# Moving the next batch's first norms into the last stage of this batch

## The chip, the cores and the metric

The kernel runs on one core of a Trainium2 chip. The metric is the device time of one execution in microseconds (us), the lower the better. The engines are named as in the profile: PE is TensorE (PEld its weight loads), DVE is VectorE, ACT is ScalarE, POOL is GpSimd, SP is SyncE, which only issues DMAs here.

## The reference

The input x is 4 batches of 96 channels over 48 x 48 positions, float32. Two residual layers follow one another, each on a group norm of its input:

```
x = x + layer0(gn(x))      # gn: 32 groups of 3 channels, mean and variance over channels and positions
x = x + layer1(gn(x))

layer0(v):  unit = v / max(norm(v over channels), 1e-12)
            sims = unit . unit at the 13 x 13 positions around each;  keep the 8 largest
            agg  = softmax(those 8) . v at the 8 positions
            enh  = agg + layernorm(v over channels, eps 1e-5) * ln_w + ln_b
            out  = enh + w2 . relu(w1 . enh + b1) + b2
layer1(v):  xi, z = split(in_proj . v)              # 192 channels each
            xi = silu(depthwise 3x3(xi));  four directional state-space scans with 16 states -> ys
            u  = layernorm(ys over 192 channels) * g + b, times z
            t  = relu(bn(c1 . u)); t = relu(bn(depthwise 3x3(t))); t = c3 . t      # 384 channels between
            out = t + t * sigmoid(se2 . relu(se1 . mean(t)))
```

"First norms" means the front of layer 0: the group norm of x, the unit vectors, and the layer norm over channels. They need only x, and nothing of the batch before.

## The kernel before

A plane is one tensor of one batch, channels on partitions, 2304 positions in the free dimension. Each engine runs its own instruction stream with a loop over the four batches (`Fori`). The order inside a stream is written out by hand, and streams meet by semaphores that are waited for with counts. `Signal.at(b, k)` is the count of the k-th event of batch b.

PSUM has 8 banks of 512 float32 columns. `plane(...)` on PE (matmuls at line 746) makes one plane product in six columns of 384, column c in bank c: each (weights, plane) pair is one matmul for each column, which the profile shows as two instructions, since the data are float32. With `halves` it raises its semaphore after columns 2 and 5 and may wait ahead of columns 0 and 3.

A batch goes through these stages:

- First norms. SP loads x to `X0` (line 365) and the masks (line 366) once the batch before no longer needs the room. DVE makes statistics (L1038, L1040), PE averages over groups (L767, L769) with DVE steps between, ACT takes the root (L508), DVE scales x to `XG` (L1052). ACT squares `XG` (L518), PE sums the squares over channels (a plane in banks 0 to 5), ACT takes Ln and Exp (-0.5 x) of it (`inverse_root`, L512, L514), PE makes the channel means, DVE subtracts them (`DD`, L1059) and makes the unit vectors `XN` (L1064), ACT squares `DD` (L522), PE makes the variances, ACT again Ln and Exp, and DVE scales `DD` to `XL` (L1067). All of these planes lie in the `work` buffer.
- 18 tiles of the window attention. POOL copies a tile's queries and keys (L417, L420), PE makes the scores (L793, L797), DVE finds the 8 largest (L1081, L1083), ACT negates the maximum (L532) and takes Exp three times (L536, L541, L545), and so on. Then come the two small matrix products and layer 1's front.
- The scans, the longest stage. PE, DVE, ACT and POOL all take part.
- The last stage. PE sums the scan outputs (`ys_psum`), ACT copies them out (L691, L693), PE makes the means and variances over 192 channels, with DVE's subtractions (L1235, L1236) and ACT's squares (L695, L697) between; ACT takes Ln and Exp of the variances (L512, L514 again), DVE scales (L1241), PE makes the two z planes and DVE gates with them (L1246). PE then makes three planes of c1; ACT evicts each in two halves into a padded image (L704). DVE does the depthwise convolution of two of the three images (L1135, L1138), PE that of the third as nine diagonal matmuls for each column (`taps`). ACT applies Relu (L708, L712), PE makes c3, ACT evicts it with its sum (L715), and the small SE products follow (PE L993, L996, ACT L718 to L723). DVE makes the output (L1254, L1256) and ACT issues its DMA (L725).

On each engine the first norms of a batch stand at the head of the loop body. ACT waits for the output to be ready before it issues its DMA and branches back:

```
alone(act, (out_ready, out_ready.at(b)))
act.dma_start(out[bass.ds(b * C, C), :], u(OUT, L, C)).then_inc(stored.sem, 16)
```

Of the kernel before, what the change touches and what calls it, by code (L numbers as in the profile page):

```python
# [28 lines left out]
BATCH, C, H, W = 4, 96, 48, 48  # L29
L = H * W  # L30
# [5 lines left out]
CH = ROWS * W  # L36
# [77 lines left out]


def build(nc, x, pack, back, xpw, masks, maskq, sels, out):
# [3 lines left out]
    with ExitStack() as ctx:  # L120
# [88 lines left out]
        XG, XN, XL, SQ, NR, DD = (k * L for k in range(6))  # L209
# [9 lines left out]
        def tb(name, t, rows=128):  # L219
# [4 lines left out]
        X0 = XS[0][0:C, :]  # L224
# [28 lines left out]
        MIX = [4 * L, 3 * L, 2 * L]  # L253
        T3, OUT = 0, L
# [4 lines left out]
        x_free = sig("x_plane_free")  # L259
        x_in, mask_in, xpw_in, stored = (sig(n) for n in ("x_in", "masks_in", "xpw_in", "stored"))  # L260
        gn_stat, gn_mv, gn_mean, gn_mg, gn_dev, gn_vc, gn_var, gn_std, gn_rstd, xg_ready = (
            sig(n, p) for n, p in (("gn_stats", 2 * NCH), ("gn_channel", 2), ("gn_mean", 2), ("gn_mean_sb", 2),
                                   ("gn_dev", 2), ("gn_second", 2), ("gn_var", 2), ("gn_std", 2),
                                   ("gn_rstd", 2), ("gn_out", 2)))
        sq_ready, ssq_ready, nrm_ln, nrm_inv, xn_ready = (sig(n) for n in (
            "squares", "norm2_psum", "norm_ln", "norm_inv", "unit_vectors"))
        mu_ready, dev_ready, dsq_ready, lvar_ready, lvar_ln, linv, lnorm = (sig(n) for n in (
            "ln0_mean", "ln0_dev", "ln0_dev2", "ln0_var", "ln0_var_ln", "ln0_inv", "ln0_scaled"))
# [73 lines left out]

        LOADS = 4 * 16
# [13 lines left out]
        def _(sp):  # L357
# [3 lines left out]
            sp.dma_start(BK[:, :], back).then_inc(loaded.sem, 16)  # L361
            with sp.Fori(0, BATCH) as b:

                alone(sp, (x_free, x_free.at(b)))
                sp.dma_start(X0, x[bass.ds(b * C, C), :]).then_inc(x_in.sem, 16)
                sp.dma_start(MK, masks).then_inc(mask_in.sem, 16)
# [30 lines left out]
                sp.wait_ge(ys_psum.sem, ys_psum.at(b))  # L397
                sp.sem_inc(x_free.sem, 1)
# [4 lines left out]
        def _(pool):  # L403

            pool.sem_inc(x_free.sem, 1)
            pool.sem_inc(stored.sem, 16)
            pool.sem_inc(ready.sem, 1)
            with pool.Fori(0, BATCH) as b:

                xn_img, xg_img = image(u(XN, L, C)), image(u(XG, L, C))  # L410
# [84 lines left out]
        def _(act):  # L495
# [8 lines left out]

            with act.Fori(0, BATCH) as b:
                def group_norm(l):
                    act.wait_ge(gn_var.sem, gn_var.at(b, l + 1))
                    f(small(STD), PS[0:C, 7, 1:2], ACT.Sqrt, bias=small(EPS5)).then_inc(gn_std.sem, 1)  # L508

                def inverse_root(dst, src, bias, ln, done):  # L510

                    f(chunked(dst), src, ACT.Ln, bias=bias).then_inc(ln.sem, 1)  # L512
                    act.wait_ge(ln.sem, ln.at(b))
                    f(dst, dst, ACT.Exp, scale=-0.5).then_inc(done.sem, 1)  # L514

                group_norm(0)
                act.wait_ge(xg_ready.sem, xg_ready.at(b, 1))
                f(u(SQ, L, C), u(XG, L, C), ACT.Square).then_inc(sq_ready.sem, 1)  # L518
                act.wait_ge(ssq_ready.sem, ssq_ready.at(b))
                inverse_root(u(NR, L, C), ps6(C), small(LEAST), nrm_ln, nrm_inv)  # L520
                act.wait_ge(dev_ready.sem, dev_ready.at(b))
                f(u(SQ, L, C), u(DD, L, C), ACT.Square).then_inc(dsq_ready.sem, 1)  # L522
                act.wait_ge(lvar_ready.sem, lvar_ready.at(b))
                act.wait_ge(xn_ready.sem, xn_ready.at(b))
                inverse_root(u(NR, L, C), ps6(C), small(EPS5), lvar_ln, linv)


# [30 lines left out]
                group_norm(1)  # L558
# [140 lines left out]
                inverse_root(u(SD), ps6(128), small(EPS5, 128), yvar_ln, yinv)  # L699
                act.wait_ge(pad2_zero.sem, pad2_zero.at(b))  # L700
                for k in range(3):
                    for h in range(2):
                        act.wait_ge(c1_psum.sem, c1_psum.at(b, 2 * k + h + 1))
                        f(interior(u(PAD2[k], PADN))[:, 3 * h:3 * h + 3], ps_rows(128)[:, 3 * h:3 * h + 3],  # L704
                          ACT.Relu, bias=small(B1C + k, 128), scale=small(S1 + k, 128)).then_inc(c1_pad.sem, 1)
# [23 lines left out]
        def _(pe):  # L729
# [5 lines left out]
            def plane(lhs_rhs, rows, done, lo=0, halves=None):  # L735


                for c in range(NCH):
                    if halves is not None and c % 3 == 0:
                        if c == 3:  # L740
                            last.then_inc(done.sem, 1)
                        if halves:
                            signal, count = halves[c // 3]
                            pe.wait_ge(signal.sem, count)
                    for k, (lhs, rhs) in enumerate(lhs_rhs):
                        last = mm(PS[lo:lo + rows, c, 0:CH], lhs, rhs(c), start=(k == 0),  # L746
                                  stop=(k == len(lhs_rhs) - 1))
                last.then_inc(done.sem, 1)
# [14 lines left out]

            with pe.Fori(0, BATCH) as b:
                def group_norm(l):
                    pe.wait_ge(gn_mv.sem, gn_mv.at(b, l + 1))
                    mm(PS[0:C, 7, 0:1], w("gmean", C), small(MV), start=True, stop=True).then_inc(gn_mean.sem, 1)  # L767
                    pe.wait_ge(gn_vc.sem, gn_vc.at(b, l + 1))
                    mm(PS[0:C, 7, 1:2], w("gmean", C), small(VC), start=True, stop=True).then_inc(gn_var.sem, 1)  # L769

                group_norm(0)
                pe.wait_ge(sq_ready.sem, sq_ready.at(b))
                plane([(w("sum96", C), cut(u(SQ, L, C)))], C, ssq_ready)
                pe.wait_ge(nrm_ln.sem, nrm_ln.at(b))
                plane([(w("mean96", C), cut(u(XG, L, C)))], C, mu_ready)
                pe.wait_ge(dsq_ready.sem, dsq_ready.at(b))
                plane([(w("mean96", C), cut(u(SQ, L, C)))], C, lvar_ready)


                xn_img = image(u(XN, L, C))  # L780
                pe.wait_ge(mask_in.sem, b * 16 + 16)
# [70 lines left out]
                for k in range(2):  # L852
                    plane([(w("w1", C, k * C, C), cut(u(XL, L, C)))], C, hid_psum,
                          halves=[(hid_ready, hid_ready.at(b, h + 1)) for h in range(2)] if k else ())
# [4 lines left out]
                group_norm(1)  # L859
# [116 lines left out]
                plane([(w("mean192"), cut(u(SA))), (w("mean192"), cut(u(SBQ)))], 128, yvar_psum)  # L976
                pe.wait_ge(yvar_ln.sem, yvar_ln.at(b))
# [3 lines left out]
                plane([(w("z_b", C), cut(u(ZG, L, C)))], 64, z_psum)  # L981
                pe.wait_ge(u_ready.sem, u_ready.at(b, 2))
                for k in range(3):
                    plane([(wb("c1a", 128, k * 128, 128), cut(u(YA))),
                           (wb("c1bm", 128, k * 128, 128), cut(u(YB)))], 128, c1_psum,
                          halves=[(c1_pad, c1_pad.at(b, 2 * k + h - 1)) for h in range(2)] if k else ())
                pe.wait_ge(c1_pad.sem, c1_pad.at(b))
                pe.wait_ge(bdiag.sem, bdiag.at(b))
                plane(taps(u(PAD2[2], PADN), u(BDIAG, 9 * 128)), 128, c2_psum, halves=())
# [11 lines left out]
        def _(dve):  # L1001
# [32 lines left out]
            with dve.Fori(0, BATCH) as b:  # L1034
                def group_norm(l, src, dst):
# [355 lines left out]
```

## Time and profile before

| what | value |
|---|---|
| median of 3 runs | 5653.98 us (5653.42 to 5655.51) |
| profiled execution | 5637.09 us, of which the span is 5635.3 us |
| busy share of the span: DVE, PE, POOL, ACT | 82%, 70%, 69%, 62% |
| mean granted PE clock | 0.892 of full speed |

The span runs from the first to the last instruction of the profiled execution. An engine is busy while it executes; waits, branches and DMA issues are not counted. The granted clock is what the throttle allowed PE, with 1.00 for full speed. A timeline row has the start, the busy time, engine, line and operation, `out<-in` by the program's names, and in brackets how long the engine was idle before and what ended that. The chain of waits is followed back from the last instruction; "issue" in it is time in which an engine waited for nothing that the profile shows.

### The profile page before, as it was taken

The page shows a single profiled execution, that of the slowest core. Times are in us where ns is not written, and L with a number is a line of the kernel's source. Part 1 is how long each engine was busy: PE and PEld are TensorE (multiplying, and loading weights), DVE is VectorE, ACT ScalarE, POOL GpSimd, SP SyncE. Part 2 cuts the span into 40 slices and gives each one's busy share as a digit, 9 for nine tenths or more (in the row PEclk, how much of TensorE's full clock was granted, in tenths as well). Part 3 has the DMA queues.
Part 4 walks back from the last instruction along what each step waited for, and adds up shares of the span by engine and source line. Part 5 has one row for each costly group of instructions (what it writes and reads, how often), then busy time and mean ns, then how long its engine had stood idle before and what let it go on. Part 6 is the DMA issues. An engine that isn't in the chain of part 4 may idle for free.

```text
span 5635.3 us, 52661 instructions
## 1 busy us (share of the span) xinstructions
PE 3916.7 (70%) x12696; PEld 1865.5 (33%) x12696; DVE 4635.3 (82%) x3901; ACT 3475.3 (62%) x3784; POOL 3869.0 (69%) x2948
## 2 busy tenths in 40 slices
PE   7766666667876666666787666666678766666667
PEld 4322222224532222222453222222245322222324
DVE  4599999984459999998445999999844599999984
ACT  4577777742457777774245777777424577777742
POOL 2299989870229998987022999898702399989870
PEclk9898989899789898989978989898997898989899
DMA  0122212110012112211001212221100121212210
GB/s 23 44 65 65 65 62 68 62 45 9 7 44 68 62 65 65 65 62 45 9 7 44 68 62 65 64 66 62 45 13 4 47 65 62 67 63 65 65 42 7
DMA packets 108686, 279.09 MB, mean 50 GB/s; under 512 B 21892, under 2 KB 21892, under 8 KB 107236
## 3 DMA queue, kind: packets, MB, share of 16 engines
q1 hardware_dynamic: 107908, 271.91, 15.8%
q10 hardware_dynamic: 448, 3.54, 0.2%
q8 instruction: 114, 1.87, 0.1%
q14 instruction: 216, 1.77, 0.1%
HBM read 262.39 MB, written 5.90 MB: 48 GB/s over the span
## 4 chain that ended last, share of the span: by engine, by line
DVE 34%; issue 31%; PE 28%; ACT 4%; POOL 2%; DVEq 1%; DMA 0%; ACTq 0%; POOLq 0%; SPq 0%
PE psum L746 14%; DVE work L1210 14%; DVE psum L1196 9%; PE psum L936 5%; DVE work L1157 3%; DVE work L1172 2%; PE psum L809 2%; DVE work L1220 1%; POOL work L456 1%; PE psum L918 1%; PE psum L793 1%; PE psum L901 1%; PE psum L880 1%; PE psum L828 1%; PE psum L873 1%
## 5 line engine op out<-in xcount | busy, mean ns | idle before, releaser
L456 POOL TENSOR_TENSOR work<-work 128x768 f32<-128x768 f32 x1152 | 2149.7, 1872 | 55.6 <-ACT work L665 55.6
L936 PE MATMUL psum<-work,packed_weights 128*128 128x512 f32 (+1 forms) x4608 | 1922.6, 545 | 94.1 <-DVE work L1181 46.9
L918 PE MATMUL psum<-b_c_split_rows,state_selectors 96*128 96x512 bf16 x3312 | 896.2, 356 | 1327.0 <-DVE work L1210 1253.7
L656 ACT ACTIVATE work<-work,neg_a 128x768 f32<-128x768 f32 x1152 | 1026.0, 930 | 1016.2 <-PE psum L936 1013.0
L1210 DVE TENSOR_TENSOR_SCAN work<-work,small,psum 128x768 f32<-128x768 f32 x768 | 1388.4, 1808 | 43.2 <-DVE psum L1196 1.9
L475 POOL TENSOR_TENSOR work<-work,c_rows_spread 128x768 f32<-128x768 f32 x648 | 1176.5, 1816 | 117.2 <-DVE work L1210 113.8
L936 PEld LDWEIGHTS psum<-work,packed_weights 128*128 128x128 f32 x4608 | 883.0, 213 | 929.1 <-issue 814.6
L1196 DVE TENSOR_TENSOR psum<-work,psum 128x768 f32<-128x768 f32 x1152 | 1083.5, 941 | 45.1 <-POOL work L456 38.8
L665 ACT ACTIVATE work<-work,small,neg_a 128x768 f32<-128x768 f32 x1152 | 1077.6, 1017 | 6.0 <-POOL small L469 2.3
L918 PEld LDWEIGHTS psum<-b_c_split_rows,state_selectors 96*128 96x128 bf16 x3312 | 222.7, 102 | 1947.1 <-DVE work L1210 1688.2
L1210 DVE TENSOR_TENSOR_SCAN work<-work,psum 128x768 f32<-128x768 f32 x384 | 671.1, 1748 | 7.5 <-ACT work L656 1.8
L1220 DVE TENSOR_TENSOR work<-work,psum 128x768 f32<-128x768 f32 x504 | 475.5, 943 | 0.0
L746 PE MATMUL psum<-work,packed_weights 96*96 96x384 f32 (+3 forms) x720 | 311.7, 600 | 126.3 <-ACT work L697 29.4
L417 POOL COPY work<-work 96x128 f32<-96x128 f32 x72 | 20.7, 287 | 541.6 <-DVE work L1064 541.6
L438 POOL TENSOR_TENSOR work<-work 128x768 f32<-128x768 f32 x72 | 130.6, 1814 | 291.3 <-ACT work L611 291.3
L469 POOL COPY small<-work 128x1 f32<-128x1 f32 x768 | 162.8, 212 | 227.6 <-DVE work L1210 227.0
L746 PE MATMUL psum<-work 128*128 128x384 f32 x864 | 280.8, 486 | 10.5 <-ACT work L704 5.6
L1138 DVE SCALAR_TENSOR_TENSOR work<-work,packed_weights 128x2304 f32<-128x2304 f32 x96 | 251.4, 2619 | 3.4
L746 PEld LDWEIGHTS psum<-work,packed_weights 96*96 96x96 f32 (+3 forms) x720 | 151.8, 216 | 282.9 <-issue 136.3
L430 POOL TENSOR_TENSOR work<-work 128x560 f32<-128x560 f32 x72 | 98.5, 1368 | 197.4 <-ACT work L545 197.2
L746 PEld LDWEIGHTS psum<-work 128*128 128x128 f32 x864 | 162.5, 189 | 128.8 <-ACT work L704 8.1
L665 ACT ACT_TABLE_LOAD x148 | 189.9, 1283 | 20.0 <-DVE work L1172 17.4
(140 smaller groups left out, 3741.6 us busy)
## 6 DMA issues: line engine op xcount, KB each, us to landing
c_rows_spread<-c_rows SPq DMA_DIRECT2D x1296, 192.0 KB, 3.3
b_c_split_rows<-work SPq DMA_DIRECT2D x48, 144.0 KB, 3.6
scan_input<-in_x SPq DMA_DIRECT2D x4, 864.0 KB, 6.4
out<-work ACTq DMA_DIRECT2D x4, 864.0 KB, 4.9
c_rows<-dt_and_c_rows SPq DMA_DIRECT2D x4, 576.0 KB, 5.0
work<-in_xpw SPq DMA_DIRECT2D x4, 258.0 KB, 2.7
packed_weights<-in_pack SPq DMA_DIRECT2D x1, 979.5 KB
b_c_split_rows<-in_masks SPq DMA_DIRECT2D x4, 236.2 KB
```

Source lines behind the costliest of these rows:

```text
L456: nc.gpsimd.tensor_tensor(ring(G, t), ring(G, t), u(UX[r % 2], PC), ALU.mult)\
L475: nc.gpsimd.tensor_tensor(ring(A, t), ring(G, t), CR[:, k * PC:(k + 1) * PC], ALU.mult)\
L656: f(ring(A, t), u(DL[r % 2], PC), ACT.Exp, scale=NA[:, k:k + 1]).then_inc(a_ready.sem, 1)
L665: f(ring(G, t), u(CS[r % 2], PC), ACT.Sigmoid, scale=NA[:, k:k + 1], bias=small(LNC, 128))\
L746: last = mm(PS[lo:lo + rows, c, 0:CH], lhs, rhs(c), start=(k == 0), stop=(k == len(lhs_rhs) - 1))
L918: last = mm(PS[:, bank + c0 // 512, 0:cw], spread, PBC[:, 2 * which + s, at + c0:at + c0 + cw], start=True, stop=True)
L936: last = mm(PS[:, Y_BANK + c0 // 512, 0:cw], ident, ring(A, t)[:, c0:c0 + cw], start=(n == 0), stop=(n == NSTATE - 1), skip_group_check=True)
L1138: v.scalar_tensor_tensor(out=image(acc), in0=src, scalar=wk, in1=image(acc), op0=ALU.mult, op1=ALU.add)\
L1157: v.scalar_tensor_tensor(out=u(TL, PC), in0=u(TL, PC), scalar=LOG_MARGIN, in1=u(TW, PC), op0=ALU.add, op1=ALU.min).then_inc(sp_log1p.sem, 1)
L1196: v.tensor_tensor(vk, ring(G, t), vk, ALU.mult).then_inc(v_ready.sem, 1)
L1210: v.tensor_tensor_scan(hk, dk, wk, CARRY[:, n:n + 1] if i > 0 else 0.0, ALU.mult, ALU.add)\
L1220: v.tensor_tensor(ak, gk, two_banks(C_BANK), ALU.mult).then_inc(ch_dve.sem, 1)
```

## The change

The norms leave the head of the loop. For the first batch they run ahead of the loop, on every engine. For batch b + 1 they run inside the last stage of batch b; the last batch too does this, for a plane past the end (x is padded with a copy of the first batch), which nothing uses. `Signal.after(b, k)` counts events for it.

- SP loads the next x and masks at the end of the body, behind the same wait for `ys_psum`, with no wait for `x_free`, which is gone. The wait for the stored output moves from the unit vectors to the first write of `X1`.
- The planes move: `XG`, `XN` to `XS[1]`, `XS[2]`, `DD` to `RD`, `SQ`, `NR` to `CR`, `XL`, `NL` to parts of `work` that the last stage no longer uses.
- PE makes the means, sums of squares and variances a column at a time, in banks 6 and 7 in turn (`small_bank`). A column from the third on waits until the reader of the column two before it is done. Columns stand between those of the c1 planes and of the taps plane (`between`).
- ACT reads each column with its own Ln, between its evictions. Two Exps of a whole plane (`inverses`) follow the last variance Ln, ahead of the Relus of L708. The root of the first group norm is Ln and Exp instead of Sqrt and a reciprocal.
- DVE subtracts means a column at a time ahead of its first depthwise convolution. It makes unit vectors and `XL` behind the second.
- With `halves`, `plane` raises its first semaphore from the matmul of column 2 as before, whatever stands between.

```diff
 # PE
+            def mean_columns(b, c):
+                pe.wait_ge(xg_ready.sem, xg_ready.after(b, 1))
+                if c >= 2:
+                    pe.wait_ge(dev_ready.sem, dev_ready.after(b, c - 1))
+                mm(small_bank(c), w("mean96", C), columns_of(XG, c), start=True, stop=True).then_inc(mu_ready.sem, 1)
+            def square_columns(b, c):
+                pe.wait_ge(sq_ready.sem, sq_ready.after(b))
+                if c < 2:
+                    pe.wait_ge(dev_ready.sem, dev_ready.after(b, 5 + c))
+                else:
+                    pe.wait_ge(nrm_ln.sem, nrm_ln.after(b, c - 1))
+                mm(small_bank(c), w("sum96", C), columns_of(SQ, c), start=True, stop=True).then_inc(ssq_ready.sem, 1)
+            def var_columns(b, c):
+                pe.wait_ge(dsq_ready.sem, dsq_ready.after(b))
+                if c < 2:
+                    pe.wait_ge(nrm_ln.sem, nrm_ln.after(b, 5 + c))
+                else:
+                    pe.wait_ge(lvar_ln.sem, lvar_ln.after(b, c - 1))
+                mm(small_bank(c), w("mean96", C), columns_of(SQ, c), start=True, stop=True).then_inc(lvar_ready.sem, 1)
...
                 plane([(w("mean192"), cut(u(SA))), (w("mean192"), cut(u(SBQ)))], 128, yvar_psum)
+                norm_mean(gn_mv.after(b, 1))
+                norm_var(gn_vc.after(b, 1))
                 pe.wait_ge(yvar_ln.sem, yvar_ln.at(b))
...
                 plane([(w("z_b", C), cut(u(ZG, L, C)))], 64, z_psum)
+                mean_columns(b, 0)
+                mean_columns(b, 1)
                 pe.wait_ge(u_ready.sem, u_ready.at(b, 2))
+                def between_c1(k):
+                    def step(c):
+                        if k == 0 and 1 <= c <= 4:
+                            mean_columns(b, c + 1)
+                        if k == 0 and c == 5:
+                            square_columns(b, 0)
+                        if k == 1 and c <= 4:
+                            square_columns(b, c + 1)
+                    return step
+                def between_taps(c):
+                    if c < 3:
+                        var_columns(b, 2 * c)
+                        var_columns(b, 2 * c + 1)
 # ACT
-                inverse_root(u(SD), ps6(128), small(EPS5, 128), yvar_ln, yinv)
+                f(chunked(u(SD)), ps6(128), ACT.Ln, bias=small(EPS5, 128)).then_inc(yvar_ln.sem, 1)
+                first_norm_ln(b)
+                act.wait_ge(yvar_ln.sem, yvar_ln.at(b))
+                f(u(SD), u(SD), ACT.Exp, scale=-0.5).then_inc(yinv.sem, 1)
+                first_norm_scale(b)
+                squares(b)
                 act.wait_ge(pad2_zero.sem, pad2_zero.at(b))
...
+                padded(0, 0)
+                padded(0, 1)
+                norm_ln(b, 0)
+                norm_ln(b, 1)
+                norm_ln(b, 2)
+                padded(1, 0)
+                norm_ln(b, 3)
+                norm_ln(b, 4)
+                padded(1, 1)
+                norm_ln(b, 5)
+                dev_squares(b)
+                padded(2, 0)
+                padded(2, 1)
+                for c in range(NCH):
+                    var_ln(b, c)
+                inverses(b)
 # DVE
                 v.tensor_tensor(chunked(u(YB, L, 64)), chunked(u(YB, L, 64)), ps6(64), ALU.subtract)\
                     .then_inc(yd_ready.sem, 1)
+                next_stats(b)
+                next_groups(b)
                 dve.wait_ge(yinv.sem, yinv.at(b))
...
+                    if k == 0:
+                        next_norm(b)
+                for c in range(NCH):
+                    next_dev(b, c)
                 for k in range(2):
                     dve.wait_ge(c1_pad.sem, c1_pad.at(b, 2 * k + 2))
                     depthwise(u(MIX[k]), u(PAD2[k], PADN), w("c2w", 128, 9 * k, 9), 8 * k, btap, bconv)
+                next_unit(b)
+                next_local(b)
 # SP
-                sp.wait_ge(ys_psum.sem, ys_psum.at(b))
-                sp.sem_inc(x_free.sem, 1)
+                alone(sp, (ys_psum, ys_psum.at(b)))
+                sp.dma_start(X0, x[bass.ds(b * C + C, C), :]).then_inc(x_in.sem, 16)
+                sp.dma_start(MK, masks).then_inc(mask_in.sem, 16)
```

`padded(k, h)` is the old eviction of half h of c1 plane k (L704). `norm_ln`, `var_ln` are an Ln of 96 x 384 from PSUM; `squares`, `dev_squares` the old plane-wide Squares; `next_dev` a subtraction of 96 x 384 from PSUM; `next_norm`, `next_unit`, `next_local` the old plane-wide L1052, L1064, L1067; `norm_mean`, `norm_var` the old L767, L769; `next_stats`, `next_groups` the old statistics and group steps.

## Rows read from the trace of the kernel before

**Rows 1.** Chain of waits, first batch boundary (start us, us, what)

```profile
1404.96 2.62 DVE work L1256
...
1408.65 6.09 issue
...
1414.83 1.28 ACT L508
```

**Rows 2.** Timeline of ACT, tile 0 after boundaries 1 and 3 (start, us)

```profile
1457.59 0.20 ACT L532 ACTIVATE small<-small 128x1 f32<-128x1 f32 x1 [3.68 <-DVE small L1081]
...
1458.55 0.73 ACT L541 ACTIVATE work<-psum,small 128x560 f32<-128x560 f32 x1 [0.33 <-DVE work L1083]
...
4274.53 0.73 ACT L541 ACTIVATE work<-psum,small 128x560 f32<-128x560 f32 x1 [0.33 <-DVE work L1083]
```

**Rows 3.** Timeline of DVE, last stage and boundary 1; last row boundary 3

```profile
1311.67 5.14 DVE L1241 SCALAR_TENSOR_TENSOR work<-work,packed_weights 128x2304 f32<-128x2304 f32 x2 [17.73 <-ACT work L514]
...
1325.70 2.61 DVE L1246 SCALAR_TENSOR_TENSOR work<-work,packed_weights,psum 64x2304 f32<-64x2304 f32 x1 [6.36 <-PE psum L746]
...
1361.78 21.20 DVE L1138 SCALAR_TENSOR_TENSOR work<-work,packed_weights 128x2304 f32<-128x2304 f32 x8
1404.77 0.15 DVE L1254 TENSOR_SCALAR small<-small 96x1 f32<-96x1 f32 x1 [21.80 <-ACT small L723]
...
1410.97 2.86 DVE L1038 BATCH_NORM_STATS2 small<-scan_input 96x6 f32<-96x384 f32 x6 [3.40 <-issue]
...
4220.91 2.62 DVE L1256 SCALAR_TENSOR_TENSOR work<-work,small,x_after_layer 96x2304 f32<-96x2304 f32 x1
```

**Rows 4.** Timeline of PE, last stage; last row a first-norms plane

```profile
1328.36 23.49 PE L746 MATMUL psum<-work,back_weights 128*128 128x384 f32 x72 [2.77 <-DVE work L1246]
1353.26 35.10 PE L746 MATMUL psum<-work 128*128 128x384 f32 x108 [1.41 <-ACT work L704]
1388.19 11.77 PE L746 MATMUL psum<-work,back_weights 128*96 128x384 f32 x36
...
1403.22 0.48 PE L996 MATMUL psum<-small,back_weights 48*96 48x1 f32 x2 [0.35 <-ACT small L720]
...
1429.53 7.47 PE L746 MATMUL psum<-work,packed_weights 96*96 96x384 f32 x12 [2.27 <-ACT work L512]
```

**Rows 5.** Timeline of ACT, last stage: y norm, second c1 eviction

```profile
1308.22 1.28 ACT L514 ACT_TABLE_LOAD   x1
1309.51 2.12 ACT L514 ACTIVATE work<-work 128x2304 f32<-128x2304 f32 x1
...
1336.41 1.32 ACT L704 ACTIVATE work<-psum,small 128x1152 f32<-128x1152 f32 x1 [2.55 <-PE psum L746]
```

**Rows 6.** Windows at the first batch's end (last columns PEclk, DMA, GB/s)

```profile
1328.40:1400.00 71.60, 70.16 (x216) 39.74 (x216) 44.66 (x18) 15.04 (x10) 0.00 (x0) 1.00 0.00 0
1408.00:1451.00 43.00, 22.15 (x41) 10.14 (x42) 10.34 (x14) 16.62 (x11) 1.72 (x4) 0.62 0.07 22
1451.00:1470.50 19.50, 16.05 (x57) 11.15 (x57) 9.53 (x17) 9.98 (x20) 5.97 (x9) 0.50 0.00 0
```

**Rows 7.** Timeline of ACT, tiles 2, 3, 4 after boundary 1

```profile
1466.14 0.20 ACT L532 ACTIVATE small<-small 128x1 f32<-128x1 f32 x1 [3.52 <-DVE small L1081]
...
1472.36 0.20 ACT L532 ACTIVATE small<-small 128x1 f32<-128x1 f32 x1 [3.05 <-DVE small L1081]
...
1476.30 0.20 ACT L532 ACTIVATE small<-small 128x1 f32<-128x1 f32 x1 [1.11 <-DVE small L1081]
```

**Rows 8.** Lines, whole span: PSUM readers nearest 96x384 (mean ns)

```profile
L1196 DVE TENSOR_TENSOR psum<-work,psum 128x768 f32<-128x768 f32 x1152 | 1083.5, 941 | 45.1 <-POOL work L456 38.8 <-PE psum L918 5.5
...
L549 ACT ACTIVATE work<-psum 112x480 f32<-112x480 f32 x72 | 40.2, 558 | 0.0
```

**Rows 9.** DMA issues of the page (KB each, us to landing)

```profile
scan_input<-in_x SPq DMA_DIRECT2D x4, 864.0 KB, 6.4
```

**Rows 10.** Timeline of ACT, tile 0 of the first batch

```profile
56.19 0.73 ACT L541 ACTIVATE work<-psum,small 128x560 f32<-128x560 f32 x1 [0.33 <-DVE work L1083]
```

More of the change, by code:

```diff
@@ L113, in at, with after @@
         return b * self.per + (self.per if k is None else k)
+    def after(self, b, k=None):
+        k = self.per if k is None else k
+        return k if b is None else b * self.per + self.per + k
 def build(nc, x, pack, back, xpw, masks, maskq, sels, out):
@@ L503, in _ @@
             act.wait_ge(setup_a.sem, 3)
-            with act.Fori(0, BATCH) as b:
[L506 to L525, printed above, removed]
@@ new lines, in first_norm_ln, with first_norm_scale, squares @@
+            def first_norm_ln(b):
+                act.wait_ge(gn_var.sem, gn_var.after(b, 1))
+                f(small(STD), PS[0:C, 7, 1:2], ACT.Ln, bias=small(EPS5)).then_inc(gn0_ln.sem, 1)
+            def first_norm_scale(b):
+                act.wait_ge(gn0_ln.sem, gn0_ln.after(b))
+                f(small(RSTD), small(STD), ACT.Exp, scale=-0.5).then_inc(gn0_rstd.sem, 1)
+            def squares(b):
+                act.wait_ge(xg_ready.sem, xg_ready.after(b, 1))
+                f(SQ, XG, ACT.Square).then_inc(sq_ready.sem, 1)
@@ new lines, in inverses @@
+            def inverses(b):
+                act.wait_ge(nrm_ln.sem, nrm_ln.after(b))
+                f(NR, NR, ACT.Exp, scale=-0.5).then_inc(nrm_inv.sem, 1)
+                act.wait_ge(lvar_ln.sem, lvar_ln.after(b))
+                f(NL, NL, ACT.Exp, scale=-0.5).then_inc(linv.sem, 1)
+            first_norm_ln(None)
+            first_norm_scale(None)
+            squares(None)
+            for c in range(NCH):
+                norm_ln(None, c)
+            dev_squares(None)
+            for c in range(NCH):
+                var_ln(None, c)
@@ L733, in _, with plane @@
             pe.wait_ge(ready.sem, CONSTS)
-            def plane(lhs_rhs, rows, done, lo=0, halves=None):
+            def plane(lhs_rhs, rows, done, lo=0, halves=None, between=None):
                 for c in range(NCH):
@@ L740, in plane @@
                         if c == 3:
-                            last.then_inc(done.sem, 1)
+                            first.then_inc(done.sem, 1)
                         if halves:
@@ L747, in plane @@
                                   stop=(k == len(lhs_rhs) - 1))
+                    if c == 2:
+                        first = last
+                    if between is not None:
+                        between(c)
                 last.then_inc(done.sem, 1)
@@ L762, in taps, with norm_mean @@
                         for k in range(9)]
-            with pe.Fori(0, BATCH) as b:
[L765 to L781, printed above, removed]
+            def norm_mean(count):
+                pe.wait_ge(gn_mv.sem, count)
+                mm(PS[0:C, 7, 0:1], w("gmean", C), small(MV), start=True, stop=True).then_inc(gn_mean.sem, 1)
@@ L782, in _ @@
+            norm_mean(gn_mv.after(None, 1))
+            norm_var(gn_vc.after(None, 1))
+            for step in (mean_columns, square_columns, var_columns):
+                for c in range(NCH):
+                    step(None, c)
+            with pe.Fori(0, BATCH) as b:
+                xn_img = image(XN)
+                pe.wait_ge(mask_in.sem, mask_in.at(b))
                 pe.wait_ge(lvar_ln.sem, lvar_ln.at(b))
@@ L1069, in _ @@
+            next_stats(None)
+            next_groups(None)
+            next_norm(None)
+            for c in range(NCH):
+                next_dev(None, c)
+            next_unit(None)
+            next_local(None)
+            with dve.Fori(0, BATCH) as b:
                 dve.wait_ge(lnorm.sem, lnorm.at(b))
-                xl_img = image(u(XL, L, C))
+                xl_img = image(XL)
                 for t in range(TILES + 2):
```

154 lines of the change are left out of this document (95 added, 59 removed).

## The prediction

> **What bounds the kernel now.** I read the chain of waits at a batch boundary first, then the timelines of DVE, ACT and PE around it, then the windows for the clock. Whole-span busy shares decide nothing here: the change touches two stretches, and each has its own limit.
>
> *The boundary.* In the chain the last operation of a batch (L1256, the output) ends at 1404.96 + 2.62 = 1407.58. Then 6.09 us lie on ACT with nothing the profile shows in the way, and ACT's first instruction of the next batch comes at 1414.83 [rows 1]. I call this the restart, 1414.83 - 1407.58 = 7.25 us. From there the norms run as one chain across DVE, PE and ACT. ACT's large Exp of tile 0 (L541) starts at 1458.55 [rows 2], 50.97 us after the output; at the third boundary it is 4274.53 - 4223.53 = 51.00 us [rows 2, 3]. No other stage runs in these 51 us.
>
> *The last stage.* Here PE is the path: three c1 planes (23.49 us), an idle 1.41 for ACT's last eviction, the taps plane (35.10), then c3 (11.77) directly behind [rows 4]. DVE is idle in three places: 17.73 us before the y norm's scaling, 6.36 before the second gating, 21.80 before the SE factor [rows 3].
>
> **The change part by part.**
>
> *Removed: the norms between batches.* In the changed kernel tile 0 needs the restarts, MAX8 and ACT's small operations. DVE restarts 3.40 us after the output [rows 3], so its MAX8 falls in ACT's 7.25. ACT then has L532 to L541, 0.96 us, of which 0.33 was a wait for DVE that will be over [rows 2]: 0.63. The last table of a batch is now Sigmoid's instead of Exp's, so the first tile adds one load, 1.28 [rows 1]. Together 7.25 + 0.63 + 1.28 = 9.16 against 51.0: 41.8 us saved at each of three boundaries. The Trainium skill, page "ScalarE: Activation LUTs", section "What ACT_TABLE_LOAD costs", gives about 2.66 us for a switch, 1283 ns of load and 1380 ns of drain. The trace agrees with the load alone: the load at 1308.22 is followed by its Exp at 1309.51, 1.29 us later [rows 5]; with the skill's figure the saving would be 40.4 and the sum about 4 us higher, and the trace's figure stays.
>
> *Upstream in the last stage: 0.3 us.* Six statistics, the aggregate and the group mean sit in DVE's 17.73 us gap. The load of x, and that of the masks behind it, stay on SP behind the same wait for ys, now ahead of SP's loop branch instead of after it; x takes 6.4 us [rows 9], is not later than before, and it was there for the old norms. PE's two one-column matmuls stand between the y variance and a wait PE has anyway. On ACT the tiny Ln goes ahead of the y norm's Exp. Such a one-column operation has the price of the 0.20 us Copy at L532 [rows 2] or a little more; I take 0.3 on the path. The scaling of x goes into DVE's 6.36 us gap and the first two means into PE's 2.77 [rows 3, 4].
>
> *Added to the dense PE stretch: 16 column matmuls.* Of 18, two are hidden as said. Five follow in c1 plane 0 (means 2 to 5, square 0), five in plane 1, six in the taps. No such interleaved column is in the trace. A full-clock column of 384 costs 23.49 / 36 = 0.6525 us (72 instructions, two to a column): 16 x 0.6525 = 10.4. The same column in the removed norms, at a granted clock of 0.62 on average [rows 6], took 7.47 / 6 = 1.25 [rows 4]: 16 x 1.25 = 20. Nothing is a bound from below, since PE has no idle time in the planes to hide them. I take 10.4, as the stretch from 1328.4 to 1400 ran at a granted 1.00, the 2.4 GHz level [rows 6].
>
> *The waits this adds, and who is behind them.* On PE a mean waits for DVE's subtraction two columns earlier, a square or variance for ACT's Ln two columns earlier; behind it stands the c1 or taps plane. DVE's subtraction is nearest to the 941 ns of 128x768, ACT's Ln to the 558 ns of 112x480 [rows 8], so half a microsecond each, against 1.3 us of c1 work or 5.85 of taps (35.10 / 6) between two columns. The tightest is square 2: it needs Ln 0, which stands on ACT behind the second eviction and a table load. Means 2 to 5 come ahead of the end of c1 plane 0, so that eviction is shifted by 0.3 + 4 x 0.65 = 2.9, from 1336.41 + 1.32 [rows 5] to 1340.6; load (1.28) and Ln (0.56) bring 1342.5. PE arrives after eight columns of c1 (1.305 each) and six new ones: 1328.36 + 0.3 + 10.4 + 3.9 = 1343.0. Stall: 0, with 1.3, a column of c1, as the upper end if a late eviction or load eats the 0.5.
>
> On DVE six subtractions stand ahead of depthwise 0. The last follows mean 5, which comes after five columns of c1 and four new ones, at 1328.66 + 6.5 + 2.6 = 1337.8; it is over before the eviction at 1340.6 that depthwise needs anyway. So depthwise moves by those 2.9 us, to an end at 1385.9 instead of 1361.78 + 21.20 = 1382.98 [rows 3]. ACT's six variance Lns, a load and two plane Exps (2.12 each [rows 5]) now stand ahead of the mix Relus: the taps start at 1353.26 + 0.3 + 10 x 0.65 = 1360.1, the sixth variance column ends three taps columns and six new ones later, at 1381.6, its Ln near 1382.4, load and Exps at 1387.9, three Relus (of at most 2.12 or so each, as wide as the Exps) at about 1394. c3 wants them at 1388.19 + 10.7 = 1398.9. About 5 us are spare. The unit vectors and scaled planes go into DVE's 21.80 us gap, and POOL's first tile copies behind them: hidden; without that cover they would cost some 6 us. Sum per batch: 0.3 + 10.4 = 10.7, four times, since the last batch computes norms of a plane nobody uses.
>
> *The start.* Before the loop the norms still run exposed. Column pipelining lets ACT and DVE read while PE goes on, but unit vectors now come after all variances and one more Exp, and the loop's table load is on the path. Following the steps I get tile 0's Exp near 54 instead of 56.19 [rows 10]: -2, between -7 and +4.
>
> *Sum.* -3 x 41.8 + 4 x 10.7 - 2 = -84.6 us. The profiled execution took 5637.1 us (span 5635.3, 1.8 around it); the median of the runs shown is 5654.0, 16.9 higher. I carry the difference over: 5654.0 - 84.6 = 5569.
>
> **The rivals.**
>
> *A. Columns wait.* The ping-pong of two banks makes PE wait for ACT. For: ACT's Lns stand in one queue with the evictions that PE waits for, and the slack found above is only 0.5 us. Against: ACT was idle 2.55 us ahead of each eviction but the first [rows 5]. At 1.3 us for four columns a batch: 4 x 5.2 = +21, 5590.
>
> *B. The other side: PE loses its clock.* If waits inside the dense stretch lower the granted clock, c1, taps, c3 and the new columns run at half: (36 + 54 + 18 + 16) columns x (1.25 - 0.65) = +74 us a batch, 5569 + 298 = 5867. It decides once more than 85 / (4 x 0.6) = 35 of the 124 columns are slow in each batch. For: the removed norms, bursts of six columns with waits between, ran at 0.62 [rows 6]. Against: the stretch kept 1.00 over idle times of 2.77 and 1.41 us [rows 4], more than any wait I find. The Trainium skill, page "TensorE: Matmul & The Clock Gate", section "A second HAM failure mode: psum-queue depth-cycling", says that a loop cycling through PSUM banks can idle often enough between matmul groups to keep falling back; by that rule this rival would hold, and the trace so far speaks against it.
>
> *C. The tiles start colder or later.* After the boundary the first tiles ran at a granted 0.50, 1.2 GHz [rows 6], 6.22 us from tile 2 to 3 against 3.94 from 3 to 4 [rows 7]. Two more slow tiles are 4.6 us a boundary. PE's own restart doesn't show before. If it is as long as ACT's, from its last matmul's end at 1403.70 [rows 4] to 1410.95, and the scores with their MAX8 take a whole slow tile's 6.22 (an estimate, from above), ACT waits until 1417.2, 2.4 us longer. Together +7.0 a boundary, +21: 5590. The opposite, an ACT restart as short as DVE's 3.40, gives -3 x 3.9: 5557.
>
> *D. It does not do what it says.* The unit vectors end after the output and the boundary stays exposed. They would have to slip from near 1389 past 1418. Then 43 us of PE columns remain without the saving: up to 5697. Only B could bring that about.
>
> **How the numbers follow.** Forecast as computed, 5569, own range 5552 to 5586: 0.64. A: 0.10. C, colder: 0.12; its short restart: 0.06. B and D: 0.06. Small mixtures near zero: 0.02. The low end, 5546, takes the short restart and the early start (5557 - 5, and some); the high end takes A and C, or columns at 1.25 us (+38): 5610. Outside lie B, D and pieces of A plus C, under 2 in 10. A difference under 0.2%, 11 us, is about what a measurement of this kernel can't tell from none. Faster by more: 0.92; within: 0.02; slower: 0.06.
>
> **What would show it.** Right: output to tile 0's Exp is 9 us, not 51, at three boundaries; from the start of c1 to that of taps 31.4 us instead of 24.9 (1353.26 - 1328.36); taps 39.0 instead of 35.1; c3 unchanged; granted 1.00 throughout; DVE waiting for the SE factor with the unit vectors done. Wrong: PE rows of the column matmuls with idle time released by ACT or DVE, granted 0.50 inside c1 or taps, mix Relus ending after taps, or more than three slow tiles behind a boundary.

## The result, and the profile after

| | before | after |
|---|---|---|
| median of 4 runs on one chip | 5653.7 us (5639.1 to 5655.5) | 5609.1 us (5599.8 to 5617.0) |
| profiled execution, span | 5637.1, 5635.3 us | 5617.0, 5615.2 us |
| mean granted PE clock | 0.892 | 0.881 |

The ratio is 0.9926, 95% interval 0.9903 to 0.9949: 0.74% faster, where 1.5% was forecast. In the trace after, the first batch ends at 1435.60, not 1407.58, for the most part since its tiles and its last stage are longer. Lines have moved: the output is L1401 (L1256 before), a tile's small Copy L566 (L532), its large Exp L575 (L541), the plane matmuls L804 (L746).

**The boundary.** The timeline of ACT, from the SE factor to tile 4, and below it that of DVE, answer to [rows 1 to 3].

```profile
1432.51 0.26 ACT L781 ACTIVATE small<-psum,packed_weights 96x1 f32<-96x1 f32 x1
1435.87 0.41 ACTq L783 DMA_DIRECT2D out<-work  x1
1441.94 1.28 ACT L566 ACT_TABLE_LOAD   x1 [9.18 <-issue]
1443.24 0.20 ACT L566 ACTIVATE small<-small 128x1 f32<-128x1 f32 x1
...
1443.77 0.71 ACT L575 ACTIVATE work<-psum,small 128x560 f32<-128x560 f32 x1
...
1458.26 0.20 ACT L566 ACTIVATE small<-small 128x1 f32<-128x1 f32 x1 [4.08 <-DVE small L1211]
...
1465.16 0.20 ACT L566 ACTIVATE small<-small 128x1 f32<-128x1 f32 x1 [4.08 <-DVE small L1211]
```

```profile
1403.21 2.55 DVE L1183 SCALAR_TENSOR_TENSOR scan_input<-c_rows_spread,scan_input 96x2304 f32<-96x2304 f32 x1
1405.67 2.61 DVE L1189 SCALAR_TENSOR_TENSOR work<-dt_and_c_rows,packed_weights,work 96x2304 f32<-96x2304 f32 x1
1432.80 0.15 DVE L1399 TENSOR_SCALAR small<-small 96x1 f32<-96x1 f32 x1 [24.52 <-ACT small L781]
1432.98 2.62 DVE L1401 SCALAR_TENSOR_TENSOR work<-work,small,x_after_layer 96x2304 f32<-96x2304 f32 x1
1438.86 0.75 DVE L1211 MAX8 small<-psum 128x8 f32<-128x560 f32 x1 [3.26 <-PE psum L885]
```

From the end of the output (1432.98 + 2.62 = 1435.60) to the large Exp of tile 0 it is 8.17 us, where the forecast had 9.16 and the kernel before 50.97. The unit vectors (L1183) and the layer norm (L1189) end at 1408.28, and DVE then idles 24.52 us for the SE factor. So rival D is out.

**The last stage.** The timeline of PE from the first c1 plane to c3 answers to [rows 4]; L841, L850 and L859 are the columns of means, squares and variances.

```profile
1346.08 2.85 PE L804 MATMUL psum<-work,back_weights 128*128 128x384 f32 x8 [1.31 <-DVE work L1385]
1348.77 0.81 PE L841 MATMUL psum<-scan_input,packed_weights 96*96 96x384 f32 x2
1349.41 1.45 PE L804 MATMUL psum<-work,back_weights 128*128 128x384 f32 x4
...
1366.86 9.19 PE L804 MATMUL psum<-work,back_weights 128*128 128x384 f32 x28
1377.46 6.07 PE L804 MATMUL psum<-work 128*128 128x384 f32 x18 [1.41 <-ACT work L745]
1383.38 1.45 PE L859 MATMUL psum<-c_rows_spread,packed_weights 96*96 96x384 f32 x4
...
1416.29 5.97 PE L804 MATMUL psum<-work,back_weights 128*96 128x384 f32 x18
```

From c1 to the taps it is 31.38 us (31.4 forecast), from the taps to c3 38.83 (39.0). Inside there is the one idle time of 1.41 us that was there before, and none in front of a column: a column starts 0.64 us ahead of what follows it (1348.77 to 1349.41), the full-clock price. So rival A is out, and B with it, as the first of these windows says (busy time of each engine, then the granted clock); the second covers the tiles behind the boundary.

```profile
core 0: us, PE busy (x) PEld busy (x) DVE busy (x) ACT busy (x) POOL busy (x), PEclk, DMA share, GB/s
1346.10:1428.00 81.90, 80.49 (x248) 44.95 (x248) 52.70 (x26) 30.11 (x27) 3.95 (x4) 1.00 0.00 1
1433.60:1491.40 57.80, 52.03 (x195) 39.01 (x195) 24.24 (x52) 20.42 (x49) 17.59 (x24) 0.50 0.06 17
1491.40:1518.00 26.60, 26.60 (x187) 20.42 (x186) 19.77 (x47) 16.00 (x41) 13.20 (x18) 1.00 0.00 1
```

**Where the gain went.** PE stays at 0.50, 1.2 GHz, for 57.8 us from 1433.60 on, against 19.5 us in the window before [rows 6]. A tile then lasts 6.90 us (the Copies at 1458.26 and 1465.16), against 3.94 at full clock [rows 7]. Counting the intervals between the Copies of successive tiles that exceed 5 us, and the time from the first Copy to the 18th, by batch:

| | slow intervals | tile stage, us |
|---|---|---|
| before | 2, 2, 2, 2 | 69.8, 70.0, 70.0, 70.1 |
| after | 5, 7, 9, 7 | 79.4, 84.8, 90.8, 84.8 |

The span splits, all but 0.2 us of it, at these Copies and at the ends of the outputs. To the first Copy: +1.9 us. Three boundaries, output to Copy, 50.0 to 7.6: -127.3. The rest of each batch, last tile to output, four together: +45.6. Tile stages: 339.8 - 279.9 = +59.9. The sum is -19.9, and the spans differ by 5635.3 - 5615.2 = 20.1. The forecast's -84.6 is 64.7 away from that, and 59.9 of it are the tile stages. The medians differ by more, 44.6: the profiled execution after took the longest of its four, and the number of slow intervals is not the same in every execution (`base`, below); the profiled one before was 16.6 us faster than its median, where is not known.

### The profile page after: what moved, and what is told of

Its sections match the earlier page's. It is cut to its first block, busy times and chain, and to the rows that moved or that the text cites. A ratio compares the mean times of both kernels' runs of the same rounds, so it can differ in the third digit from the quotient of the medians.

```text
span 5615.2 us, 52986 instructions
## 1 busy us (share of the span) xinstructions
PE 3984.5 (71%) x12736; PEld 1922.2 (34%) x12736; DVE 4654.3 (83%) x3936; ACT 3492.0 (62%) x3842; POOL 3877.6 (69%) x2948
## 4 chain that ended last, share of the span: by engine, by line
DVE 32%; issue 31%; PE 29%; ACT 3%; POOL 3%; DVEq 1%; DMA 0%; ACTq 0%; POOLq 0%; SPq 0%
DVE work L1347 14%; PE psum L804 13%; DVE psum L1333 9%; PE psum L1025 5%; DVE work L1294 3%; DVE work L1309 2%; PE psum L897 2%; PE psum L881 2%; POOL work L471 2%; PE psum L1007 1%; DVE work L1357 1%; PE psum L916 1%; PE psum L990 1%; PE psum L969 1%; PE psum L906 1%
## 5 line engine op out<-in xcount | busy, mean ns | idle before, releaser
L432 POOL COPY work<-scan_input 96x128 f32<-96x128 f32 x72 | 29.5, 410 | 389.3 <-DVE scan_input L1183 389.3
L804 PE MATMUL psum<-work 128*128 128x384 f32 x864 | 282.8, 486 | 10.8 <-ACT work L745 5.6
L804 PE MATMUL psum<-work,packed_weights 96*96 96x384 f32 (+3 forms) x576 | 234.5, 573 | 78.3 <-ACT work L732 29.4
L804 PEld LDWEIGHTS psum<-work 128*128 128x128 f32 x864 | 162.6, 189 | 129.4 <-issue 9.6
L1294 DVE SCALAR_TENSOR_TENSOR work<-work 128x768 f32<-128x768 f32 x72 | 189.2, 2627 | 0.0
```

What stands on the lines that cost most here:

```text
L1294: v.scalar_tensor_tensor(out=u(TL, PC), in0=u(TL, PC), scalar=LOG_MARGIN, in1=u(TW, PC), op0=ALU.add, op1=ALU.min).then_inc(sp_log1p.sem, 1)
```

## The experiments

All but two of the kernels rest on `base`: the kernel after, except that the last batch reads the first batch's x again by its row number instead of a padded copy. Tile stages and intervals below are counted as above.

```diff
-sp.dma_start(X0, x[bass.ds(b * C + C, C), :])
+sp.dma_start(X0, x[bass.ds(((b + 1) & 3) * C, C), :])
```

> The changed kernel as it is, only that the last batch loads the first batch's x again by its row number instead of reading a padded copy; same data, same work. Both theories: as the changed kernel, 5600 to 5617 us, with 8 to 10 tiles of 6.9 us at a granted 0.50 behind each boundary and tile stages of 79 to 91 us (first to last L566-type Copy), against 70 in the kernel before.

5602.7 us, ratio 0.9919 (0.9894 to 0.9944); slow intervals 2, 6, 9, 8. The first tile stage takes only 69.8 us here, outside the range expected; the others take 81.8, 90.8 and 87.8. It is the changed kernel in all that matters here.

**Dense matmuls against the low clock.** `dense(n, bank)` makes n matmuls whose result nothing reads, each shown as two instructions. `dense_both` gives PE work in its waits before and behind the boundary, `dense_before` only before it.

```diff
+def dense(n, bank):
+    for _ in range(n):
+        mm(PS[:, bank, 0:256], ident, PK[:, 0:256], start=True, stop=True)
 sims(t)
+if t == 1: dense(10, 4)         # dense_both only
...
+dense(5, 6)                     # behind c3, ahead of the wait for its mean
...
+dense(9, 6)                     # behind the SE products, at the end of the body
```

> The changed kernel with matmuls added on PE that nobody reads (float32, 128x256, into a PSUM bank that is free there): 5 behind c3, 9 at the end of the loop body, 10 behind the scores of tile 1. Theory cold entry (the tile stage starts with PE at 1.2 GHz, and its short matmuls between waits don't raise the clock for 8 to 10 tiles): dense work up to tile 2 keeps or raises the clock, the three later tile stages come back to 70 us or less, and the time falls by 3 x 15 = 45 us and up to 10 more for the first batch, to 5550 to 5570. Theory place (the tiles are slow because queries and keys are now read from the scan_input buffers): no gain, 0 to 10 us slower than the changed kernel.

5588.8 us, 0.9904 (0.9878 to 0.9931), a smaller gain than the theory of the clock expected; slow intervals 1, 5, 9, 2. At the first boundary the dense matmuls did keep the clock at 1.00 across it, and it fell 1.2 us after PE had resumed from the wait behind them. PE's timeline there, then two windows of the same kernel:

```profile
1430.35 4.58 PE L793 MATMUL psum<-packed_weights 128*128 128x256 f32 x20
1437.29 0.62 PE L911 MATMUL psum<-packed_weights,work 96*112 96x96 f32 x5 [2.35 <-ACT work L583]
1438.29 1.12 PE L921 MATMUL psum<-packed_weights,work 128*112 128x128 f32 x5 [0.38 <-POOL work L445]
1439.20 2.15 PE L886 MATMUL psum<-scan_input,work 96*128 96x280 f32 x4
```

```profile
1408.00:1438.50 30.50, 26.99 (x112) 17.50 (x111) 6.05 (x9) 10.38 (x19) 1.64 (x3) 1.00 0.10 32
1438.50:1444.00 5.50, 5.50 (x21) 3.95 (x20) 2.45 (x5) 1.70 (x6) 2.75 (x4) 0.50 0.00 0
```

Ten matmuls at full clock last 4.58 us and leave 2.35 us of the wait for ACT open. After that idle time the tile's work runs at half speed (four instructions of L886 in 2.15 us instead of the 1.16 of tile 1), although PE is busy for all of the 5.50 us.

> The changed kernel with only the 14 matmuls that nobody reads behind c3 and at the end of the loop body, none between tiles 1 and 2. Theory cold entry: the first tile stage stays as in the changed kernel (79 us); the three later ones are near 70 us if dense work before the loop's branch is enough (5560 to 5575), or stay at 85 if PE's wait for ACT behind tile 1 (3.9 us in the changed kernel) lets the clock fall again (5600 to 5617). Theory place: as the changed kernel.

5596.5 us, 0.9892 (0.9852 to 0.9933); slow intervals 5, 8, 7, 9 in the profiled execution. Work ahead of the boundary alone didn't help there: PE's wait for ACT behind tile 1's scores grows to 6.82 us, and the granted clock falls in it (0.61 on average from 1434.60 to 1441.30, 1.00 ahead of it). But the four runs spread from 5566.7 to 5613.0 and the profiled one is the slowest, so a gain in others is not excluded.

**The rival: where the planes lie.** The kernel before, with XG and XN moved to the buffers that the change uses.

```diff
-X0 = XS[0][0:C, :]
+X0, XGP, XNP = XS[0][0:C, :], XS[1][0:C, :], XS[2][0:C, :]
...
-    group_norm(0, X0, u(XG, L, C))
+    group_norm(0, X0, XGP)          # and so at all uses of XG and XN
```

> The kernel before with one part of the change alone: the group-normed plane and the unit vectors lie in the scan_input buffers 1 and 2, as in the changed kernel; norms stay at the head of the loop. Theory cold entry: as the kernel before, within 0.3%, tile stages of 70 us. Theory place: tile stages of 80 to 90 us, 40 to 60 us slower than the kernel before.

1.0009 (0.9994 to 1.0023), tile stages 69.8, 67.9, 70.5, 70.0. The place of the planes costs nothing; this theory falls.

**The dense matmuls behind the boundary alone.** `dense_tile1` keeps only `dense(10, 4)` behind tile 1's scores. `dense_all` has 16 there, with 5 and 9 before the boundary and 20 ahead of the loop.

> The changed kernel (x by row number) with 10 matmuls that nobody reads behind the scores of tile 1 alone, in every batch. In the run with dense matmuls in three places these cost the first batch one interval of 9.6 us instead of 5.1, and every tile behind it took 3.9 us. Theory cold entry, with a rise that dense work brings: all four tile stages 70 to 73 us, no more than one or two slow tiles; against 70, 82, 91, 88 us in the run that this starts from: 5602 - 45 = 5545 to 5570. Rival, that the first batch's rise there was chance: 5 to 9 slow tiles remain behind the boundaries and the time is 5590 to 5620.

5554.1 us (5549.2 to 5556.6), 0.9836 (0.9821 to 0.9851). Tile stages are 72.1, 67.5, 67.8 and 67.9 with one slow interval each, the one that holds the dense matmuls; together they are 4.6 us shorter than before the change. Against `base` they are 54.9 us shorter together, and the span is 48.3 shorter. PE's timeline at the first boundary and a window of it:

```profile
1432.39 7.43 PE L793 MATMUL psum<-packed_weights 128*128 128x256 f32 x20
1439.65 0.58 PE L911 MATMUL psum<-packed_weights,work 96*112 96x96 f32 x5
1440.07 0.71 PE L921 MATMUL psum<-packed_weights,work 128*112 128x128 f32 x5
1440.62 1.11 PE L886 MATMUL psum<-scan_input,work 96*128 96x280 f32 x4
```

```profile
1438.40:1505.00 66.60, 65.55 (x454) 50.15 (x453) 47.60 (x114) 39.55 (x98) 35.17 (x48) 1.00 0.00 1
```

Here the dense matmuls start at the low clock, last 7.43 us instead of 4.58 and fill the whole wait. The clock rises before they end, and 66.6 us of tiles then run at 1.00. Nothing else was changed and the output to tile 0's Copy takes 7.6 us as in `base`: the slow tiles are what the forecast lacked.

> The changed kernel with matmuls that nobody reads in every idle time of PE from c3 to tile 2: 5 behind c3, 9 at the end of the loop body, 16 behind the scores of tile 1 (10 left 2.35 us of waiting for ACT, and the clock fell right behind it), and 20 ahead of the loop. Theory cold entry: the granted clock stays 1.00 from c1 through the tile stage behind every boundary, tile stages of 66 to 70 us from the first Copy to the last, 5535 to 5560 us. Rival, that the tile stage can't hold the clock whatever precedes it: granted 0.50 within the first tiles again, 5580 to 5610.

5554.4 us, 0.9835 (0.982 to 0.985): more of it gives no more. The 16 matmuls make the first batch's interval 11.6 us, longer than the wait they fill.

**The restart.** The output's DMA is issued by SP instead of ACT, without dense matmuls.

```diff
 # SP, behind the load of the masks
+alone(sp, (out_ready, out_ready.at(b)))
+sp.dma_start(out[bass.ds(b * C, C), :], u(OUT, L, C)).then_inc(stored.sem, 16)
 # ACT, end of the body
-alone(act, (out_ready, out_ready.at(b)))
-act.dma_start(out[bass.ds(b * C, C), :], u(OUT, L, C)).then_inc(stored.sem, 16)
```

> The changed kernel (x by row number) with the output's DMA issued by SP instead of ACT, so that ACT branches back behind its last Sigmoid and not behind the output. In the changed kernel ACT's restart, 1441.9 against the output's end at 1435.6, holds up tile 0, which DVE has ready near 1439.7. Theory restart: output to tile 0's Copy 4 us instead of 7.6, so 3 x 3.6 = 11 us of gain, if the number of slow tiles is the same; the total alone may not tell, since one slow tile is 3 us. Rival, that ACT's restart is held by the output's DMA itself: 7.6 as before.

5541.2 us (5535.5 to 5564.1), 0.9823 (0.9802 to 0.9845). Output to tile 0's Copy is 4.1, 4.0 and 4.3 us instead of 7.6. ACT's timeline, below it DVE's:

```profile
1415.94 0.26 ACT L783 ACTIVATE small<-psum,packed_weights 96x1 f32<-96x1 f32 x1
1418.25 1.28 ACT L568 ACT_TABLE_LOAD   x1 [2.05 <-issue]
1423.12 0.20 ACT L568 ACTIVATE small<-small 128x1 f32<-128x1 f32 x1 [3.59 <-DVE small L1211]
```

```profile
1416.42 2.62 DVE L1401 SCALAR_TENSOR_TENSOR work<-work,small,x_after_layer 96x2304 f32<-96x2304 f32 x1
```

The table load now starts before the output is over and ends 0.5 us behind it (1419.53 against 1419.04), and DVE's MAX8 sets tile 0. These 3.5 us at three boundaries are 10.5. Most of the rest came from fewer slow intervals, 2, 3, 4 and 2, with tile stages of 69.2, 73.3, 76.4 and 70.4, together 40.9 us less than in `base`, which the change of the DMA's engine was not meant to touch. Of the 59.4 us between the spans, 8 lie elsewhere and were not traced further.

**Both.** `dense_out_sp` has SP issue the output and `dense(5, 6)`, `dense(9, 6)`, 9 behind tile 1's scores and 20 ahead of the loop; `dense_out_sp5` has 5 behind tile 1's scores, since the wait there is shorter now.

> Both: matmuls that nobody reads in PE's idle times (5, 9, 9 and 20 ahead of the loop), and the output's DMA on SP. If both theories hold, granted 1.00 through the boundary, tile stages of 66 to 70 us and 4 us from output to tile 0: 5525 to 5550 us. If only the clock: 5535 to 5560. If neither: 5590 to 5610.

5534.7 us (5528.7 to 5538.1), 0.9800 (0.9786 to 0.9813).

> The changed kernel with the output's DMA on SP and matmuls that nobody reads behind c3 (5), at the end of the loop body (9), ahead of the loop (20), and only 5 instead of 9 behind the scores of tile 1, where 9 made that interval 7.1 to 8.8 us instead of 5.8. If 5 keep the clock: that interval near 6 us and 3 x 1.5 to 3 us less than 5535: 5526 to 5531. If 5 are too few: slow tiles of 6.9 us come back, 5535 to 5555.

5533.3 us (5524.7 to 5536.9), 0.9802 (0.9788 to 0.9816); tile stages 66.2, 67.0, 66.9 and 68.7. The second lies between the two ranges expected of it. The two are the same within their intervals, and the fastest of all kernels here, 2.0% under the kernel before.

**The kernel before with the same matmuls**, 10 behind tile 1's scores.

> The kernel before with 10 matmuls that nobody reads behind the scores of tile 1, as in the run of the changed kernel that this is compared with (5554 us). If the cold tiles are all that separated the forecast from the result, the kernel before gains little from the dense matmuls, since its tile stages are 70 us with two slow tiles and PE has 3.5 us to spare there: 0 to -10 us, 5635 to 5650, and the change itself, at an equal number of slow tiles, is worth -85 to -95 us. Rival, that dense matmuls speed up the tile stage of any kernel and hide another loss of the change: 5600 to 5620 here.

5630.0 us, 0.9965 (0.9954 to 0.9975). Its tile stages are 68.7, 68.3, 68.6 and 68.3. The profiled tile stages are only some 1.5 us shorter each and the span 0.8 us, while the timed runs are 20 us faster. The two profiles don't compare well: the one before was faster than its median, and this one is the slowest of its ten; where the rest comes from stays open. Between `before_dense` and `dense_tile1`, both with one slow interval a batch, the spans are 5634.5 and 5551.9: -82.6 us for the change, against -84.6 forecast. By the ratios it is 0.9836 / 0.9965 = 0.987, -73 us, and both are less than the 85 to 95 expected.

**The columns' price.** `dense_tile1` with each column inside the loop made twice, in all three kinds:

```diff
+if b is not None:
+    mm(small_bank(c), w("mean96", C), columns_of(XG, c), start=True, stop=True)
 mm(small_bank(c), w("mean96", C), columns_of(XG, c), start=True, stop=True).then_inc(mu_ready.sem, 1)
```

> The changed kernel with 10 matmuls that nobody reads behind the scores of tile 1 (5554 us) and each of the 18 column matmuls inside the last stage made twice, the first time without a signal. Theory of the forecast (16 of 18 lie on PE's path at 0.65 us, with no wait between them): from the start of c1 to c3 80.6 us instead of 70.2, and 4 x 10.4 to 4 x 11.5 in all: 5595 to 5602. Rival, that ACT's or DVE's queues set the pace and PE has slack: less than +20 us.

5591.3 us, 0.9906 (0.9891 to 0.9921), just under the range expected; against `dense_tile1` the spans are 5592.8 - 5551.9 = +40.9 us. PE's timeline:

```profile
1336.93 2.85 PE L809 MATMUL psum<-work,back_weights 128*128 128x384 f32 x8
1339.62 0.81 PE L847 MATMUL psum<-scan_input,packed_weights 96*96 96x384 f32 x2
1340.27 0.81 PE L848 MATMUL psum<-scan_input,packed_weights 96*96 96x384 f32 x2
1340.91 1.46 PE L809 MATMUL psum<-work,back_weights 128*128 128x384 f32 x4
...
1417.46 2.74 PE L809 MATMUL psum<-work,back_weights 128*96 128x384 f32 x8
```

From c1 to c3 it is 80.53 us, against 70.21 in `dense_tile1` and after: 10.3 for 16 more columns, 0.645 each. Four batches make 41.3. The columns lie on the path at their full-clock price.

## Why the prediction was half right

- *The boundary* held: 42.4 us saved at each by tile 0's Copy (50.0 to 7.6), 42.8 by its Exp, forecast 41.8. Of the forecast's 9.16 us the restart took 6.34 (1441.94 - 1435.60) instead of 7.25, the table load and the gap behind it 1.30 instead of 1.28, and Copy to Exp 0.53 instead of 0.63.
- *The columns* held. Forecast 10.7 a batch; from c1 to c3 measured 70.21 - 59.83 [rows 4] = 10.38, and for everything between the last tile and the output 45.6 / 4 = 11.4 (16.5, 7.1, 8.2 and 13.8 by batch, so the 0.3 us upstream can't be told from it). `columns_twice` shows the mechanism: each column adds 0.645 us.
- *The start* had the wrong sign, a small term: +1.9 instead of -2, inside its bounds. Three rows of it are below.
- *The tile stage* is where the forecast failed. It entered the sum at nothing, and rival C put "two more slow tiles" and 4.6 us a boundary on it, taken from the two slow intervals of [rows 7]. There were 3 more in the first batch and 5 to 7 more in the others, +9.6, +14.8, +20.8 and +14.7 us. The mechanism was named, its size was not bounded by anything in the trace: the number of slow tiles was read as a property of the boundary, when only the time at which the clock happened to rise had been seen. The forecast's own sign of error, more than three slow tiles behind a boundary, is what the trace shows. The late PE that rival C added did not come: MAX8 of tile 0 ends at 1439.61, ahead of ACT's 1441.94. With dense matmuls in the wait the changed kernel measures 5554 us, 5561 by its ratio to the forecast's 5654.0, under the 5569. But the kernel before gains some 20 us from the same matmuls, so like for like the change is worth 73 to 83 us, against 84.6.

What sets how long the clock stays low is not settled. PE's work from tile 0's scores on is the same in both kernels, and the clock rose by itself after two slow intervals before, after two to four with SP's DMA, and after two to nine in the kernel after and `base`. What differs is what PE did ahead of it. Before, the norm planes ran there at 0.62 on average [rows 6]; after, PE rests from the end of c3 but for the SE products. PE's wait for ACT behind tile 1's scores is no such difference: 3.45 us before and 3.87 after at the first boundary. Nor do slow tiles need it: in the first batch of the kernel after it is 0.32 us, and five slow intervals follow. PE's timeline, one row before, then two after:

```profile
1460.43 1.05 PE L818 MATMUL psum<-packed_weights,work 96*112 96x96 f32 x5 [3.45 <-ACT work L549]
```

```profile
59.95 1.05 PE L906 MATMUL psum<-packed_weights,work 96*112 96x96 f32 x5 [0.32 <-ACT work L583]
...
1445.64 1.05 PE L906 MATMUL psum<-packed_weights,work 96*112 96x96 f32 x5 [3.87 <-ACT work L583]
```

That PE's rest ahead of the boundary is the cause is only argued: `dense_before` gave PE work there and shows no sure gain. What the dense matmuls behind tile 1's scores do is clearer, at least in the first batch: there is next to no wait there to fill, and in the four kernels without them (after, `base`, `dense_before`, `out_by_sp`) 5, 2, 5 and 2 slow intervals follow, while `dense_both`, `dense_tile1` and `columns_twice` have the one that holds them (9.4 to 9.6 us long). That points to the added work and not to the missing wait.

The timeline of ACT at the start, before; then those of ACT, DVE and POOL, after:

```profile
12.78 1.28 ACT L508 ACT_TABLE_LOAD   x1 [2.14 <-DVE small L1030]
18.61 0.26 ACT L508 ACTIVATE small<-psum,small 96x1 f32<-96x1 f32 x1 [4.54 <-PE psum L769]
```

```profile
18.62 1.28 ACT L522 ACT_TABLE_LOAD   x1 [8.53 <-PE psum L834]
...
20.19 1.28 ACT L526 ACT_TABLE_LOAD   x1
...
49.94 2.61 DVE L1189 SCALAR_TENSOR_TENSOR work<-dt_and_c_rows,packed_weights,work 96x2304 f32<-96x2304 f32 x1
50.20 2.50 POOL L432 COPY work<-scan_input 96x128 f32<-96x128 f32 x1 [49.74 <-DVE scan_input L1183]
...
53.24 0.29 POOL L432 COPY work<-scan_input 96x128 f32<-96x128 f32 x1
...
58.06 0.73 ACT L575 ACTIVATE work<-psum,small 128x560 f32<-128x560 f32 x1 [0.33 <-DVE work L1213]
```

Before, the one table load of the group norm was over before ACT's operand came. After, the loads for its Ln and its Exp lie on the path, 1.28 us each, and POOL's first copy takes 2.50 us instead of 0.29, 2.2 more. The forecast's -2 names none of the three.

## What to carry to other kernels

Work moved off an exposed stretch may also take away what that stretch did to PE's clock (here that is argued, not shown), so the stage behind it has to be costed at both levels of the clock, with every one of its slow units as the bound and not the few that the old trace shows. Where PE waits at the head of a stage of short matmuls, dense matmuls that nothing reads and that fill the wait were worth 0.8% here (ratios 0.9919 and 0.9836). Once a boundary is short, look at which engine issues the last DMA: the engine that has to compute first behind the branch should not, which was worth 3.5 us a boundary here.

## What was not expected of the hardware

- The granted clock stayed at 0.50 for 57.8 us in which PE was busy for 52.03, in a stage that ran on at 1.00 for the rest. In `dense_tile1` it rose to 1.00 while ten dense matmuls of 128x256 float32 ran (1432.39 to 1439.82).
- ACT's first instruction behind its own output DMA came 6.34 us after the output; with SP issuing, ACT idled 2.05 us for nothing that the profile shows, and its restart was hidden.
- The POOL copy of 96x128 took 2.50 us beside a DVE operation of 2.61 us that reads two tensors from SBUF, against 0.29 alone. The Trainium skill, page "GPSIMD Engine Reference", section "8. Key points", says that POOL shares its SBUF interfaces with VectorE and contends with instructions with two SBUF inputs; these rows agree with that.
